# Attention scores of a decoder layer as four TensorE tiles of 32 query columns instead of two of 64

**Trace summary.** One profiled execution on the slowest core, in us unless ns is written; L12 is line 12 of the kernel. 1 busy time (PEld: TensorE's weight loads), 2 busy tenths in 40 slices (PEclk: granted clock), 3 DMA queues, 4 the chain that ended last, 5 costly groups with the idle time before them and its releaser, 6 DMA issues.

```text
span 456.3 us, 18150 instructions
## 1 busy us (share of the span) xinstructions
PE 385.5 (84%) x7780; PEld 287.1 (63%) x7780; DVE 320.6 (70%) x934; ACT 223.9 (49%) x400; POOL 171.7 (38%) x167
## 2 busy tenths in 40 slices
PE   3429696689599999999999999999979998797892
PEld 1106464466477777767776777777667786675671
DVE  2494464366558768876988698868887688398874
ACT  3314255344446466646665666564625556624330
POOL 8429352417401623262236323634535240222122
PEclk9658998799979999999999999999989999999897
DMA  7482728733773177416743583356331812000001
GB/s 225 144 258 75 233 104 202 165 96 101 150 205 105 51 148 184 125 50 139 165 111 105 127 187 84 97 143 108 106 62 40 175 41 59 4 4 0 24 1 46
DMA packets 26591, 50.74 MB, mean 111 GB/s; under 512 B 3984, under 2 KB 17040, under 8 KB 24976
## 3 DMA queue, kind: packets, MB, share of 16 engines
q1 hardware_dynamic: 26160, 48.77, 41.9%
q10 hardware_dynamic: 352, 0.82, 0.6%
HBM read 34.63 MB, written 14.68 MB: 108 GB/s over the span
## 4 chain that ended last, share of the span: by engine, by line
PE 66%; DVE 14%; DMA 5%; issue 5%; ACT 3%; POOL 3%; SPq 2%; ACTq 1%; POOLq 0%; DVEq 0%
PE bank L546 13%; PE bank L654 12%; PE bank L591 7%; PE bank L482 6%; PE bank L622 6%; PE bank L600 6%; PE bank L484 5%; PE bank L483 5%; DMA q_rowsB<-scratch_qB 3%; DVE moe L1093 3%; PE bank L537 2%; DVE stats L1004 2%; DVE neg_maxB L981 1%; PE bank L610 1%; SPq L280 1%
## 5 line engine op out<-in xcount | busy, mean ns | idle before, releaser
L821 ACT ACTIVATE probs<-bank 128x512 f32<-128x512 f32 x128 | 69.5, 596 | 47.3 <-PE bank L546 46.1
L1093 DVE SCALAR_TENSOR_TENSOR moe<-bank,gate,moe 128x128 f32<-128x128 f32 x256 | 72.0, 344 | 14.7 <-PE bank L654 13.7
L654 PEld LDWEIGHTS bank<-w,act_h 128*128 128x128 f32 x576 | 73.2, 194 | 11.3 <-ACT act_h L840 4.6
L654 PE MATMUL bank<-w,act_h 128*128 128x128 f32 x576 | 76.5, 281 | 2.6 <-ACT act_h L840 2.5
L840 ACT ACTIVATE act_h<-bank 128x512 f32<-128x512 f32 x72 | 41.7, 592 | 70.5 <-PE bank L484 70.0
L600 PE MATMUL bank<-probs,den_ones 128*32 128x64 f32 x2048 | 55.9, 222 | 4.5 <-issue 4.3
L981 DVE TENSOR_REDUCE neg_maxA<-bank 128x8 f16<-128x512 f32 x64 | 41.1, 688 | 19.9 <-PE bank L546 19.8
L981 DVE TENSOR_REDUCE neg_maxB<-bank 128x8 f16<-128x512 f32 x64 | 41.2, 689 | 18.4 <-PE bank L546 18.4
L600 PEld LDWEIGHTS bank<-probs,den_ones 128*32 128x32 f32 x2048 | 40.4, 112 | 6.0 <-issue 6.0
L622 PE MATMUL bank<-wo,ctx_s 128*64 128x128 f32 x512 | 33.6, 287 | 3.3 <-DVE ctx_s L997 3.1
L622 PEld LDWEIGHTS bank<-wo,ctx_s 128*64 128x64 f32 x512 | 29.6, 143 | 5.6 <-DVE ctx_s L997 4.2
(11 more groups left out here) (171 smaller groups left out, 764.2 us busy)
## 6 DMA issues: line engine op xcount, KB each, us to landing
q_rowsA<-scratch_qA SPq DMA_DIRECT2D x8, 384.0 KB
q_blockA<-scratch_qA SPq DMA_DIRECT2D x32, 96.0 KB
k_rowsA<-scratch_kA SPq DMA_DIRECT2D x8, 384.0 KB
k_blockB<-scratch_kB SPq DMA_DIRECT2D x16, 192.0 KB
q_rowsB<-scratch_qB SPq DMA_DIRECT2D x8, 384.0 KB
q_blockB<-scratch_qB SPq DMA_DIRECT2D x16, 192.0 KB
k_rowsB<-scratch_kB SPq DMA_DIRECT2D x8, 384.0 KB
k_blockA<-scratch_kA SPq DMA_DIRECT2D x24, 96.0 KB
```

What stands on the lines that cost most here:

```text
L654: mm = pe.matmul(to[:, t * P:(t + 1) * P], source[:, t * P:(t + 1) * P], w2[:, e, :], start=True, stop=True)
L821: act.activation(probs[:, t % 2, half * 512:half * 512 + 512], place["t", a, n, t, half][:, :], ACT.Exp, scale=SCALE).then_inc(probs_ready ...
L1093: ins = dve.scalar_tensor_tensor(out=moe[:, n % 2, t, :], in0=place["expert", n, e][:, t * P:(t + 1) * P], scalar=gate[:, n % 2, t, column ...
```

**Timings so far.**

| what | before |
|---|---|
| median time of 3 runs | 456.47 us (455.71 to 460.23) |
| profiled execution, its own time | 458.93 us |
| its span in the profile | 456.3 us |
| granted TensorE clock, mean | 0.938 |
| TensorE matmul busy | 385.5 us (84%), 7780 matmuls |
| TensorE weight load busy | 287.1 us (63%), 7780 loads |
| VectorE busy | 320.6 us (70%) |
| ScalarE busy | 223.9 us (49%) |
| GpSimd busy | 171.7 us (38%) |
| chain that ended last, TensorE's share | 66% |
| same chain, VectorE's share | 14% |
| scores (L546) in the chain | 13% |
| context and its sums (L591, L600) in the chain | 7% and 6% |

**Computes.**

```python
scores = jnp.einsum('bihd,bjhd->bhij', q, k) * scale          # self-attention
weights = jax.nn.softmax(scores, axis=-1)
attn = jnp.einsum('bhij,bjhd->bhid', weights, v)
...
scores = jnp.einsum('bhqd,bhqwd->bhqw', q, k_win)             # cross-attention
e = jnp.exp(scores - jnp.max(scores, axis=-1, keepdims=True))
...
x = _layernorm(x + self_attention(x, w_qkv, w_out))
x = _layernorm(x + cross_attention(x, ctx_1024, ctx_1024, ...))
x = _layernorm(x + moe_ffn(x, ...))
```

**Patch.**

`half_scores` makes four matmuls per head group, each with 32 query columns as its weights and 32 output partitions, instead of two with 64. The moving operand of the two matmuls that belong to one sequence is the same, and as wide as before. `scores` and `t_scores` both call it.

```diff
             def half_scores(dst, t, half, a, rows, blocks):
                 n_g, width = H // HEADS_IN[a] // 2, HEADS_IN[a] * S
                 for gg in range(n_g):
                     g = n_g * half + gg
-                    for b in range(2):
-                        lo = t * P + 64 * b
-                        mm = pe.matmul(dst[64 * b:64 * b + 64, gg * width:gg * width + width],
-                                       rows[a][:, g, lo:lo + 64], blocks[a][:, :, g, lo:lo + 64],
+                    for c in range(4):
+                        lo = t * P + 32 * c
+                        b = t * P + 64 * (c // 2)
+                        mm = pe.matmul(dst[32 * c:32 * c + 32, gg * width:gg * width + width],
+                                       rows[a][:, g, lo:lo + 32], blocks[a][:, :, g, b:b + 64],
                                        start=True, stop=True, skip_group_check=True)
                 return mm
```

**Estimate beforehand.** TensorE was taken to bound the attention stretches. The terms were 456.5 - 11 (shape changes) + 2 (short matmuls) + 14 (packet waits) = about 461 us, stated as 460 us, 8 times in 10 between 447 and 475.

**After the run.** The kernel now needs 5.7% more time.

The kernel after takes 480.94 us (median of 4 runs, 479.32 to 483.38); the kernel before, measured beside it, 456.09 us. By the medians that is 24.9 us slower. The ratio is 1.0569, with a 95% interval of 1.0525 to 1.0613.

What follows compares the result with a forecast made beforehand.

Steps and rivals of the forecast that it cites:

- a change of tile shape: Between score and context matmuls in attention: each change costs about 0.12 us, some six per full slot, about 0.7 us per slot.
- 11 us less: Attention stretches: with scores and context of equal tile shape, the dropped shape changes save 11 us over sixteen slots.
- 2 us for denser issue: Cross-attention: at 14 ns per matmul, the many short matmuls lose perhaps 2 us.
- packets of 256 instructions would become the pace: Attention slots: a packet lasts about 2.1 us, up to 2.9 us; two or three per slot end in a wait.
- the size of one wait: TensorE waiting for the next packet, which needs about 2.9 us: about 0.5 us each, 1.3 us per slot, 21 us in all.
- 14 us more: Packet waits in attention slots: 21 us in all after the change, against about 7 us before.

**Why the prediction was wrong.**

The main cause of the 24.9 us is the number of TensorE instructions in the attention stretches, which are used up faster than they come. With the new tile shape but half as many score matmuls, each twice as wide, the kernel took 456.4 us, as much as before (ratio 1.0009). With the old tile shape but as many score matmuls as after, each half as wide, it took 479.4 us (ratio 1.0537), against 480.9 us after (ratio 1.0569). (With half as many, every second head group's scores use another group's queries or keys, so only its time counts.) The trace shows the loss as waits of TensorE put down to issue, in which it waited for nothing else that the profile shows: 9.4 us before, 44.3 us after, and 31.5 us in the old shape with the larger count.

That these are waits for packets of 256 instructions shows in two ways. The instruction queue brought 61 packets before and 73 after, one for every 256 TensorE instructions, and 38 of the 39 waits after end 1.1 to 1.7 us after such a packet landed. And between the ends of two of these waits lie 127 or 128 matmuls, each with its weight load, or about a multiple of that (249 to 254, 377 to 380, 506, 631).

The Trainium skill says of this, in "Runtime: NRT & Kernel Launch", section "Instruction fetch mechanics", that the sequencer refills its instruction memory in blocks of 256 instructions through a DMA queue of its own. The trace agrees with the number: 127 or 128 matmuls, with as many loads, between successive waits. The same section calls the cost of crossing a block boundary mostly hidden. Here the measurement decides otherwise: 39 waits of 1.14 us on average in 478.2 us, all but one of them at such a boundary.

Point by point:

- That a change of tile shape costs about 0.12 us and that dropping it makes TensorE's work about 9 us shorter (11 us less 2 us for denser issue) was right. A score group is followed by the context after 0.44 to 0.45 us, and busy time fell from 385.5 to 377.0 us, by 8.5 us; the two terms apart were not measured. The Trainium skill has this in "TensorEngine Tiling (Array Packing)", section "Key Properties": a change of the tiling mode drains the engine. The trace agrees, with 0.34 us against 0.22 us at such a change before, and 0.23 us with one shape throughout.
- That packets of 256 instructions would become the pace, and that two or three of them in each of sixteen slots would end in a wait, was right: about 40 were forecast, and 39 waits were measured, 38 of them for packets. (A slot is the work on one attention unit of one token group.)
- The step that failed is the size of one wait. The prediction took a packet's time as 2.9 us, from a single wait of 0.66 us after some 2.1 us of work in which it counted about 240 instructions, and so gave each wait 0.5 us and all of them 21 us. The count was wrong: from 228.99 us to that wait the kernel before runs 86 matmuls, which is 172 instructions with their loads. Counted back from the wait's end at 231.80 us, 128 matmuls begin at 227.9 us, so this packet lasted 3.9 us. Two other waits before end 3.88 us apart with 127 matmuls between. In the timeline of before (the lines left out in the first part are the router's twelve matmuls):

```profile
229.22 0.41 PE L600 MATMUL bank<-probs,den_ones 128*32 128x64 f32 x16
...
229.94 0.64 PE L546 MATMUL bank<-k_blockB,q_rowsB 128*64 128x128 f16 x16
230.51 0.43 PE L591 MATMUL bank<-probs,v_blockA 128*32 128x64 f32 x16
230.76 0.39 PE L600 MATMUL bank<-probs,den_ones 128*32 128x64 f32 x10
...
394.03 0.24 PE L591 MATMUL bank<-probs,v_blockB 128*32 128x64 f32 x1 [0.58 <-issue]
...
397.91 0.37 PE L600 MATMUL bank<-probs,den_ones 128*32 128x64 f32 x11 [0.98 <-issue]
```

After the change, successive waits end 3.3 to 4.8 us apart, where the work between them takes 2.0 to 4.4 us. One wait is 1.14 us on average, and all are 44.3 us: 34.9 us more than before, where 14 us more were forecast. That mis-sized term alone is 21 us, about as much as the 20.9 us by which 480.9 us lies above the forecast 460 us.
- Data traffic is a small part of that pace. After the change, two waits ended 3.35 us apart while the DMA engines were 2% busy, and 4.10 us apart at 75%; in one run with 33 MB moved instead of 51 MB successive waits still ended 3.3 to 4.5 us apart, and a stretch that had taken 4.12 us with the DMA engines 91% busy took 3.85 us at 10%, while the two longest waits, of 4.4 and 4.7 us, became 2.4 and 0.6 us. The DMA records show what the pace is made of where waits follow each other after the change: 1.0 to 2.6 us from a wait's end to the start of the next packet, 0.9 to 1.8 us for the packet, and 1.1 to 1.7 us from its landing to the end of the next wait. Why the first and the last part take so long stays open.
- The forecast let the shorter work count as a gain beside the waits. In part it isn't one: where instructions set the pace, work that ends earlier only waits longer. With the new shape and the old number of instructions, busy time was 9.4 us less, waits for issue 7.0 us and other idle time 1.9 us more, and only 0.5 us of the span was left of it.
- It is not the number of instructions as such. With 720 more matmuls cut out of the experts' long ones, where 128 matmuls last about 7 us, the time did not change (ratio 0.9986, 0.9938 to 1.0035), while 1536 more in the attention stretches, in the old shape, cost 24.0 us.

**What to carry to other kernels.**

Where many small matmuls follow each other, count instructions per microsecond, weight loads too: here, in packet after packet, 256 of them came only every 3.3 to 4.8 us, and what TensorE had used up sooner became waits that the profile puts down to issue. In such a stretch a saving in the array's time can be lost unless instructions go with it: here the better tile shape alone, at the old count, brought nothing, and half as many score matmuls, each twice as wide, in that shape were worth 24.5 us (480.9 to 456.4 us). The pace should be read from successive waits, end to end with the instructions between them counted, and a single wait by counting 256 instructions back from its end.

**What the runs showed of the hardware that was not expected.**

The granted clock of TensorE can fall right after such a wait. In the kernel with the new shape and the old instruction count, a wait of 1.73 us ended at 229.35 us; these windows follow it (us; then TensorE's, weight loads', VectorE's, ScalarE's and GpSimd's busy time, the granted clock, the DMA share and GB/s):

```profile
229.40:230.60 1.20, 1.20 (x42) 1.03 (x41) 0.07 (x1) 1.08 (x3) 0.00 (x0) 0.56 0.31 102
230.65:232.70 2.05, 2.05 (x6) 0.73 (x6) 1.81 (x9) 1.17 (x3) 0.00 (x0) 0.50 0.09 18
234.20:240.00 5.80, 5.80 (x64) 4.97 (x62) 4.41 (x15) 2.85 (x5) 1.16 (x1) 1.00 0.69 212
```

The clock stood at its lower level, 1.2 GHz (0.50), for the experts' matmuls of 512 columns, which then started 0.43 us apart instead of 0.22 us, and was back at the upper one by 234.20 us. In the kernel after the change it fell likewise after a wait of 2.07 us that ended at 291.21 us (0.67 over the next 4.10 us). It did not do so after every wait of that length: behind one of 1.93 us that ended at 235.65 us it stayed at 1.00 over the next 3.34 us. What decides between the two was not measured.
